# Attention with score-to-sum lags of two, three and four units, and squares and scaled copies on ScalarE

**Profile.** How to read it: one execution, slowest core, us unless ns; L and a number is a source line. 1 busy time by engine, 2 the same in 40 slices (tenths; PEclk the granted TensorE clock), 3 DMA queues, 4 the chain that set the end, 5 groups by cost and what they waited for, 6 DMA issues and landing times. The chain is left out here.

```text
span 4930.7 us, 99391 instructions
## 1 busy us (share of the span) xinstructions
PE 4331.9 (88%) x42744; PEld 3230.8 (66%) x42744; DVE 2704.0 (55%) x3987; ACT 2027.3 (41%) x3193; POOL 159.6 (3%) x116
## 2 busy tenths in 40 slices
PE   4499999999999947799999999999995778777776
PEld 2288989889888924466666666667663545554544
DVE  5644444444444256634444444444437888888886
ACT  4634334334334246533333333333324455444453
POOL 0000000000000000000000000000000110110111
PEclk9799999999999978899999999999997999899998
DMA  4222222222222153312213121121203233223231
GB/s 169 83 67 75 70 74 76 70 65 74 85 64 74 35 182 115 100 49 87 63 55 93 54 84 60 61 88 56 88 12 90 78 86 84 69 74 82 80 82 50
DMA packets 158510, 382.49 MB, mean 78 GB/s; under 512 B 37799, under 2 KB 100759, under 8 KB 153933
## 3 DMA queue, kind: packets, MB, share of 16 engines
q1 hardware_dynamic: 158092, 376.50, 25.7%
HBM read 290.39 MB, written 66.18 MB: 72 GB/s over the span
## 5 line engine op out<-in xcount | busy, mean ns | idle before, releaser
L141 PE MATMUL m_ps_y<-weights,m_hh 128*112 128x512 f16 (+1 forms) x6720 | 1354.8, 358 | 21.0 <-DVE m_hh L1405 21.0
L141 PE MATMUL l_ps_h<-l_xo,weights 128*128 128x224 f16 (+1 forms) x13824 | 1197.0, 246 | 0.6 <-ACT l_h L965 0.6
L141 PEld LDWEIGHTS l_ps_h<-l_xo,weights 128*128 128x128 f16 x13824 | 1163.2, 96 | 34.6 <-issue 0.9
L141 PEld LDWEIGHTS m_ps_y<-weights,m_hh 128*112 128x112 f16 x6720 | 838.3, 130 | 453.1 <-DVE m_hh L1405 24.1
L2177 PE MATMUL a_acc<-a_sm,a_v 112*64 112x392 f16 (+7 forms) x6720 | 531.8, 293 | 205.3 <-DVE a_sm L1874 160.9
L2177 PEld LDWEIGHTS a_acc<-a_sm,a_v 112*64 112x64 f16 x6720 | 301.3, 115 | 426.1 <-DVE a_sm L1874 227.9
L1428 DVE TENSOR_TENSOR m_y<-m_ps_y,m_y 112x512 f16<-112x512 f32 x280 | 177.6, 636 | 712.2 <-ACT m_y L1382 712.2
L1382 ACT ACTIVATE m_y<-m_ps_y 112x512 f16<-112x512 f32 x280 | 154.3, 551 | 825.4 <-PE m_ps_y L141 825.4
L2036 ACT ACTIVATE a_sm<-a_ring 112x784 f16<-112x784 f32 (+3 forms) x448 | 310.4, 693 | 353.7 <-PE a_ring L2154 223.9
L1874 DVE SCALAR_TENSOR_TENSOR a_sm<-a_ring,a_sm 112x784 f16<-112x784 f32 (+3 forms) x448 | 359.8, 803 | 144.4 <-ACT a_sm L2036 143.7
L1885 DVE TENSOR_TENSOR a_sm<-a_sm,a_mask 112x1008 f16<-112x1008 f16 (+10 forms) x672 | 416.1, 658 | 0.0
(11 more groups left out here) (175 smaller groups left out, 3989.9 us busy)
## 6 DMA issues: line engine op xcount, KB each, us to landing
l_cm<-pos_d SPq DMA_DIRECT2D x56, 882.0 KB, 6.4
m_cm<-pos_d SPq DMA_DIRECT2D x56, 882.0 KB, 6.2
h_d<-l_h SPq DMA_DIRECT2D x56, 448.0 KB, 3.2
o_h<-h_d SPq DMA_DIRECT2D x56, 448.0 KB, 3.4
m_h<-h_d SPq DMA_DIRECT2D x56, 448.0 KB, 3.9
l_row<-pos_d SPq DMA_DIRECT2D x56, 441.0 KB, 8.0
m_row<-pos_d SPq DMA_DIRECT2D x56, 441.0 KB, 6.7
q_d<-a_qh SPq DMA_DIRECT2D x16, 1176.0 KB, 4.9
```

The lines of the kernel that those rows point to most:

```text
L141: mm = pe.matmul(out, lhs(a), rhs(b), start=start and i == 0, stop=stop and i == 2, skip_group_check=True)
```

**Timings so far.**

| what | value |
|---|---|
| median of 3 runs | 4932.02 us (4930.15 to 4933.45) |
| profiled execution, its own time | 4932.52 us |
| its span in the trace | 4930.7 us |
| TensorE busy, whole span | 4331.9 us (88%) |
| VectorE busy, whole span | 2704.0 us (55%) |
| ScalarE busy, whole span | 2027.3 us (41%) |
| mean granted TensorE clock | 0.95 |

**Task.**

```python
x = x + deform_conv(relu(deform_conv(gn(x), ...)), ...)     # layer 0
g = gn(x)                                                   # 32 groups
q, k, v = (einsum('bchw,oc->bohw', g, W) for W in (Wq, Wk, Wv))   # 8 heads of 32
q, k = sigmoid(q), sigmoid(k)
v = v / maximum(norm(v, axis=head_dim), 1e-12)
for w in (1, 2, 4):                       # window of 28/w pixels around each pixel
    wk  = box_sum(k, 28 // w)
    wkv = box_sum(k outer v, 28 // w)
    attn = (q . wkv) / (q . wk + 1e-6)
x = x + einsum('bchw,oc->bohw', concat(attn over w), Wout) + bout
```

**Modification.** The lags of the three windows go from 1, 2, 3 units to 2, 3, 4. The squares of v move from VectorE to ScalarE, directly behind the unit's high half. The copy of q and k scaled by 1024 is made by ScalarE from the f32 values, where VectorE made it from the f16 high half. The copy of an image's columns of statistics into `cur` is left out; the normalisation reads them in place.

```diff
         def lag(w):
-            return 1 + w
+            return 2 + w
             def norm_of(b):
-                dve.tensor_copy(cur[:], gn.cols[:, bass.ds(b, 1), :].rearrange("p b c -> p (b c)")
-                                ).then_inc(k.s_cur, 1)
-                dve.wait_ge(k.s_cur, since(b + 1))
                 dve.wait_ge(k.s_x, since(16 * (b + 1)))
                 for ct in range(CT):
-                    dve.tensor_scalar(xn[:, ct, :], xb[:, 0, ct, :], cur[:, ct:ct + 1],
-                                      cur[:, CT + ct:CT + ct + 1], ALU.subtract, ALU.mult
+                    dve.tensor_scalar(xn[:, ct, :], xb[:, 0, ct, :], gn.cols[:, b, ct:ct + 1],
+                                      gn.cols[:, b, CT + ct:CT + ct + 1], ALU.subtract, ALU.mult
                                       ).then_inc(k.s_xn, 1)
...
             def qk_low(b, j):                                   # VectorE
                 dve.wait_ge(k.s_qhi, since(NQK * b + j + 1))
-                dve.tensor_scalar(qh[:, i, 0, at], qh[:, i, 1, at], S_UP, None, ALU.mult
-                                  ).then_inc(k.s_qup, 1)
                 dve.wait_ge(k.s_qup, since(NQK * b + j + 1))
...
-            def squares(b, t):                                  # VectorE
-                dve.wait_ge(k.s_vf, since(NB * b + t + 1))
-                dve.tensor_tensor(sq[:, t % 4], vf[:, t, :], vf[:, t, :], ALU.mult).then_inc(k.s_sq, 1)
...
-                    if u - 1 in V_AT:
-                        squares(b + 1, V_AT.index(u - 1))
...
             def qk_high(b, j):                                  # ScalarE
                 act.wait_ge(k.s_sig, since(NQK * b + j + 1))
+                act.activation(qh[:, i, 0, at], qf[:, i % 2, at], ACT.Copy, scale=S_UP).then_inc(k.s_qup, 1)
                 act.activation(qh[:, i, 1, at], qf[:, i % 2, at], ACT.Copy).then_inc(k.s_qhi, 1)
...
+            def v_square(b, t):                                 # ScalarE
+                act.wait_ge(k.s_xlo, since(CT * (b + 1)))
+                act.wait_ge(k.s_n2, since(NB * b + max(0, t - 3)))
+                act.wait_ge(k.s_vf, since(NB * b + t + 1))
+                act.activation(sq[:, t % 4], vf[:, t, :], ACT.Square).then_inc(k.s_sq, 1)
...
+                    if u in V_AT:
+                        v_square(b + 1, V_AT.index(u))
```

More of the change, by code:

```diff
@@ L1604, in stage_attention @@
         gn = gn_buffers(sb, kept.stats)
-        cur = sb("cur", [128, 2 * CT])
         wqkv = sb("wqkv", [128, 2, CT, 3, C], F16)
@@ L1636, in stage_attention @@
             (s_const, s_w, s_wmax, s_wscale, s_whi, s_wlo, s_gn, s_gmm, s_sqrt, s_so, s_ones, s_x, s_res,
-             s_cur, s_xn, s_xhi, s_xlo, s_qk, s_sig, s_qhi, s_qup, s_qlo, s_qout, s_vps, s_vf,
+             s_xn, s_xhi, s_xlo, s_qk, s_sig, s_qhi, s_qup, s_qlo, s_qout, s_vps, s_vf,
              s_sq, s_n2, s_n1, s_rn, s_vn, s_vhi, s_vlo, s_s, s_hi, s_lo, s_mid, s_smp, s_av0, s_av1, s_av2,
@@ L1641, in stage_attention @@
                 nc, "a",
-                "const w wmax wscale whi wlo gn gmm sqrt so ones x res cur xn xhi xlo qk sig qhi qup qlo "
+                "const w wmax wscale whi wlo gn gmm sqrt so ones x res xn xhi xlo qk sig qhi qup qlo "
                 "qout vps vf sq n2 n1 rn vn vhi vlo s hi lo mid smp av0 av1 av2 raw0 raw1 raw2 num nrm "
@@ L1948, in _ @@
             for t in range(NB):
-                squares(0, t)
                 length(0, t)
@@ L2086, in _ @@
                 v_copy(0, t, (NQK + t) % RING)
+                v_square(0, t)
             v_root(0)
```

**After the run.** The edit saved 1.2% of the run time.

The changed kernel took 4872.56 us (median of 4 runs, 4870.34 to 4874.25) against 4932.74 us before: ratio 0.9877, 95% interval 0.986 to 0.9894, 60 us less. The profiled execution's span went from 4930.7 to 4872.5 us.

The account below looks back on a forecast made before the run. The prediction took loop latency between TensorE, ScalarE and VectorE, with no engine saturated, to bound the attention stage. Some 25 us of moved work plus 80 to 85 us of waiting, about 107 of 4932, gave 4825 us, between 4765 and 4885.

Parts of the forecast that it names:

- The lag frees TensorE's sums: Attention stage: with lags one unit longer, TensorE goes through its sums without stopping for low halves; next scores come earlier.
- Two thirds of VectorE's 121 us of waiting for high halves come back, 80 to 85 us: Attention stage: of VectorE's 121 us waiting for ScalarE's high halves, two thirds return, 80 to 85 us.
- The rest of the waiting stays in units with extra products: Units also carrying q, k, v or output products: TensorE is the longer engine; output sums' 39.5 us wait stays.
- VectorE's 35 us of moved work bring some 25: Attention stage: VectorE loses 35 us of squares and copies, nearly all saved where it is the limit, some 25 us.
- The other side, ScalarE delaying the high halves by a microsecond a unit: An image's 15 product units: ScalarE's squares delay high halves, adding 50 to 100 us, about 4960 us; slower 0.06.

**Why the prediction was right in direction and too large.**

The forecast was 4825 us, from 107 us of savings, with a range of 4765 to 4885 us; the kernel took 4872.6 us, 60 us less than before. The time lies inside the range, but the main term of the sum was about three times too large, and that the time is inside is owed to the width of the range. In what follows an image is 56 units of scores; the high half of a unit's scores is made by ScalarE, the low half by VectorE.

**The main cause of the outcome.** The change takes both work and waiting off VectorE, which works for 122 of an image's 147 us before and has next to no gap in many units. An image takes 8.2 us less, and VectorE's work in it is 6.3 us shorter and its gaps 1.8 us. With the lags alone the kernel took 4898.3 us, 37.6 us less than before; with the moved work alone 4917.2 us, 18.6 us less. Together that is 56 of the 60 us, so the longer lag is about two thirds of the gain and the moved work one third.

**The lag frees TensorE's sums: right.** The forecast was that the sums would no longer stop for the low half of the scores. Their weight loads waited 187.5 us for it before and 9.8 us after (from 3900 us to 70 us before the end).

**Two thirds of VectorE's 121 us of waiting for high halves come back, 80 to 85 us: the step that failed.** This term was mis-sized. Over the whole stage 24 us came back with both parts (136.6 to 112.5 us), and 31 us with the lags alone (136.6 to 105.6). The forecast took the total of a wait as recoverable without looking where in an image it lay. Where two masked products stand between the low halves and no extra product does, VectorE had hardly a gap: the masked products already covered the way from the scores through ScalarE to the low half. The lag could only return gaps around the narrow units (few rows of scores), where there are none or small ones, such as 1.52 and 0.51 us that became 0.89 and 0.14. Outside the units with output, q or k products VectorE's gaps were 8.5 us an image, and with the lags alone 4.7.

**The rest of the waiting stays in units with extra products: right, but far under-sized.** The forecast kept only the 39.5 us of the output sums out of the saving. Of VectorE's idle time before, about 25 us an image by adding the gaps of its timeline, 10.7 us lay in the eight output units and 6.0 us in the q and k units. The lag did not shorten these: with it alone they were 11.6 and 6.1 us. In seven of the output units TensorE is busy for 96% of the time and VectorE for 70%, and after the change VectorE's wait for the output products was longer, 51.0 to 60.8 us over the whole stage (60.7 with the lags alone). When the output product was cut to one pass of three, the kernel took 54 us less than the changed one, and that wait fell from 60.8 to 18.8 us. TensorE's load, not the lag, holds the time there, and ahead of the first output sum a chain does: 4.4 us of gap an image, in which the product waits for the last half of its operand and VectorE for the product. With the output products two units later that gap was gone, but the kernel gained only 12 us, since a copy then waited for a store.

**A TensorE that runs ahead meets the same engine again.** The wait that left the sums came up at the scores: these now wait 141.7 us for the low half two units back, whose banks they take. This alone does not show that VectorE is the limit; a loop of latencies would move a wait in the same way. What shows it, for the units with v products, is VectorE's own gaps, which there are nearly nothing (0.1 us of 18.4 before, none of 15.9 after). Taking the squares off it shortened those units, from 18.4 to 16.8 us with the moved work alone.

**VectorE's 35 us of moved work bring some 25: nearly right, by luck, since errors cancel.** VectorE lost about 45 us of work, because the low halves of q and k, which were not moved, also got 9.8 us shorter. But with the moves alone it then waited 17 us longer for high halves, and 18.6 us were left; on top of the longer lags the moved work brought some 23 to 26 us. The forecast gave ScalarE's added work no price. Inside the images VectorE's gaps grew by 1.9 us an image with the moved work alone; how much of that is ScalarE coming later and how much VectorE being done sooner was not separated. Before the first scores, where ScalarE is now busy for 24.9 of 32.8 us, it cost 4.3 us (28.5 to 32.8 us, and 28.5 with the lags alone).

**The other side, ScalarE delaying the high halves by a microsecond a unit, did not come.** It got 50.2 us of work, as estimated, and the units with v products, where the squares went, became shorter: 18.4 to 15.9 us an image. The 4960 us given for this way do not follow from its own 50 to 100 us, which on 4932 us make 4982 to 5032 us.

**What to carry to other kernels.**

Before a total of waiting time is put into a sum, spread it over the stretches of one period: here only the gaps around the narrow units were latency that a longer lag could return (8.5 us of 25 an image, of which 3.8 came back), and the larger part lay in units where another engine was full or a chain stood. When a wait moves from one instruction to the next with nearly its old size, suspect that the engine waited for is the limit, and look at that engine's own gaps before adding more lag. A lag and a move of work that act in different stretches add up; try each alone before crediting either.

**What the runs showed of the hardware.**

**A low half that doubled only behind another instruction.** Before the change 14 low halves of q and k ran while GpSimd was multiplying; 13 of them took 1.25 to 1.35 us, and the 50 others 0.57 us at most. VectorE's timeline before the change, while GpSimd multiplied from 4417.53 us on for 8.38 us:

```profile
4417.39 0.25 DVE L1834 TENSOR_SCALAR a_qh<-a_qh 128x392 f16<-128x392 f16 x1
4417.68 1.29 DVE L1837 SCALAR_TENSOR_TENSOR a_qh<-a_qf,a_qh 128x392 f16<-128x392 f32 x1
```

After the change the scaled copy ahead of it is gone from VectorE. Again 14 ran beside GpSimd, and each took 0.55 to 0.56 us; here from 4382.92 us on for 8.77 us:

```profile
4388.49 0.55 DVE L1831 SCALAR_TENSOR_TENSOR a_qh<-a_qf,a_qh 128x392 f16<-128x392 f32 x1
4388.97 0.96 DVE L1864 SCALAR_TENSOR_TENSOR a_sm<-a_ring,a_sm 112x784 f16<-112x784 f32 x1
4389.85 2.43 DVE L1875 TENSOR_TENSOR a_sm<-a_sm,a_mask 112x1568 f16<-112x1568 f16 x2
```

The pair of masked products in the last line took 1.62 us wherever GpSimd was idle, and mostly 2.43 us beside its multiplications, before and after alike. Taken singly, it is the second product of a pair that is longer: before the change it took 1.55 us in place of 0.73 (112x1120), or 1.26 in place of 0.44 (112x560), some 0.82 us more whatever its size, while the first (112x1568) took 0.96 us beside GpSimd as elsewhere, but for one of 1.64. So VectorE is slower beside GpSimd, and a short f16 copy on it seems to cost more there than its own record says, some 0.7 us each time. The link to the copy rests on these coincidences and on the kernels in which it is absent; its mechanism was not tried. The Trainium skill (GPSIMD Engine Reference, section 1, Specifications) says that GpSimd shares its SBUF interfaces with VectorE and contends with VectorE instructions that run in a 2-port mode or have two SBUF inputs. The second masked product of a pair agrees with that; the first, and the low half of q and k after the change, with two SBUF inputs as well and 0.96 and 0.55 us beside GpSimd, show no such cost.

**TensorE at half clock after a short stop.** In the changed kernel the first output product of image 4 follows 3.57 us without a matmul, and the granted clock fell within this stop (its mean there is 0.94). The stretches of that wait, of this product, and of the next one (length, busy us of PE, PEld, DVE, ACT and POOL with the count of instructions, granted clock, DMA share, GB/s):

```profile
4320.53:4324.10 3.57, 0.00 (x1) 0.03 (x1) 3.42 (x6) 0.69 (x1) 0.00 (x0) 0.94 0.00 0
4324.10:4327.10 3.00, 3.00 (x18) 2.53 (x18) 0.00 (x0) 0.00 (x0) 0.00 (x0) 0.51 0.00 0
4327.90:4329.50 1.60, 1.60 (x24) 1.46 (x18) 0.87 (x1) 1.60 (x4) 0.00 (x0) 1.00 0.00 0
```

The granted clock of the product is 0.51, the lower of the two levels (1.2 GHz), and its 18 matmuls take 3.10 us; the next product, at 1.00 (2.4 GHz), takes 1.69 us. Where the products stood two units later and the first did not wait, it took 1.67 us at a clock of 1.00. The Trainium skill (TensorE: Matmul & The Clock Gate, Part 1: The HAM clock gate) states that the gate passes either half or all of the clock pulses; these rows agree.
